# An image tower on one core: written orders per engine for the last chunk's chain, and other PSUM banks

**Profile.** One profiled execution on the slowest core, in us unless ns is written; L12 is line 12 of the kernel. 1 busy time (PEld: TensorE's weight loads), 2 busy tenths in 40 slices (PEclk: granted clock), 3 DMA queues, 4 the chain that ended last, 5 costly groups with the idle time before them and its releaser, 6 DMA issues.

```text
span 369.8 us, 7057 instructions
## 1 busy us (share of the span) xinstructions
PE 335.8 (91%) x1918; PEld 284.6 (77%) x1918; DVE 226.6 (61%) x461; ACT 209.2 (57%) x490; POOL 257.2 (70%) x272
## 2 busy tenths in 40 slices
PE   3999988999888574989999999999999999999994
PEld 2543445678776464779999999999999999999992
DVE  0224698767854235466766667666676666766665
ACT  1118875776452226356666666666666666666662
POOL 1000345867653125479999999999999999999992
PEclk9999999999686556999999999999999999999997
DMA  8920000000010101478656556456464665746202
GB/s 300 383 73 2 0 0 2 23 23 3 11 46 12 43 9 47 102 167 197 174 133 169 156 128 180 124 150 175 129 183 120 161 164 128 181 123 170 68 0 87
DMA packets 15599, 40.16 MB, mean 109 GB/s; under 512 B 2136, under 2 KB 11360, under 8 KB 15584
## 3 DMA queue, kind: packets, MB, share of 16 engines
q1 hardware_dynamic: 15584, 39.98, 39.4%
HBM read 38.76 MB, written 1.20 MB: 108 GB/s over the span
## 4 chain that ended last, share of the span: by engine, by line
PE 53%; issue 1%; DVE 1%; POOL 1%; POOLq 0%; ACT 0%; DVEq 0%
PE bank L551 18%; PE bank L542 12%; PE bank L544 12%; PE bank L543 11%; POOL hid L1054 1%; DVE xman L965 0%; POOLq L73 0%; DVE prod L944 0%; ACT hidh L774 0%; DVE hidl L950 0%; DVEq L73 0%; POOL wl L1013 0%; DVEq L943 0%; DVEq L949 0%; POOLq L1053 0%
## 5 line engine op out<-in xcount | busy, mean ns | idle before, releaser
L1054 POOL TENSOR_TENSOR hid<-prod,pat 128x392 f32<-128x392 f32 x128 | 144.2, 1145 | 17.9 <-DVE prod L944 14.1
L950 DVE TENSOR_TENSOR hidl<-hid,hidh 128x392 fp32r<-128x392 f32 x132 | 85.6, 649 | 75.8 <-ACT hidh L774 44.6
L774 ACT ACTIVATE hidh<-hid 128x392 fp32r<-128x392 f32 x132 | 69.8, 529 | 76.6 <-POOL hid L1054 76.5
L542 PE MATMUL bank<-x2h,wh 128*128 128x392 f32 x264 | 95.1, 360 | 9.8 <-POOL x2l L1027 5.1
L544 PE MATMUL bank<-x2h,wl 128*128 128x392 f32 x264 | 91.6, 347 | 0.0
L543 PE MATMUL bank<-x2l,wh 128*128 128x392 f32 x264 | 91.4, 346 | 0.0
L944 DVE TENSOR_TENSOR prod<-bank,act_g 128x392 f32<-128x392 f32 x132 | 73.9, 561 | 7.2 <-ACT act_g L768 7.1
L768 ACT ACTIVATE act_g<-bank 128x392 f32<-128x392 f32 x132 | 64.5, 489 | 6.8 <-PE bank L544 6.3
L542 PEld LDWEIGHTS bank<-x2h,wh 128*128 128x128 f32 x264 | 50.6, 192 | 16.5 <-issue 12.6
L543 PEld LDWEIGHTS bank<-x2l,wh 128*128 128x128 f32 x264 | 50.9, 193 | 0.0
L544 PEld LDWEIGHTS bank<-x2h,wl 128*128 128x128 f32 x264 | 50.7, 192 | 0.0
(11 more groups left out here) (125 smaller groups left out, 411.2 us busy)
## 6 DMA issues: line engine op xcount, KB each, us to landing
pat<-gate_scratch SPq DMA_DIRECT2D x60, 392.0 KB, 5.1
wraw<-experts SPq DMA_DIRECT2D x33, 192.0 KB, 2.3
pat<-patches SPq DMA_DIRECT2D x3, 1176.0 KB, 12.6
pat<-gate_scratch SPq DMA_DIRECT2D x16, 98.0 KB, 2.7
pat<-patches SPq DMA_DIRECT2D x2, 588.0 KB, 5.1
out<-xman SPq DMA_DIRECT2D x4, 196.0 KB, 2.1
wts<-weights SPq DMA_DIRECT2D x1, 691.0 KB, 7.0
cst<-consts SPq DMA_DIRECT2D x1, 520.5 KB, 7.4
```

The lines of the kernel that those rows point to most:

```text
L542: pe.matmul(b[:, 0:CW], wh[:, hs, a:a + P], x2h[:, c, :], start=True, stop=False)
L774: act.activation(hidh[:, slot, :], hid[:, s, :], ACT.Copy).then_inc(hidh_ready, 1)
L950: dve.tensor_tensor(hidl[:, slot, :], hid[:, s, :], hidh[:, slot, :].bitcast(F32), ALU.subtract).then_inc(hidl_ready, 1)
L1054: pool.tensor_tensor(hid[:, s, :], prod[:, s, :], gate, ALU.mult).then_inc(hid_ready, 1)
```

**Old kernel.**

| what | value |
|---|---|
| median of three runs | 371.12 us |
| the profiled execution's own time | 371.56 us |
| its span | 369.8 us |
| TensorE matmul busy over the span | 335.8 us (91%) |
| 120 to 126 us: TensorE busy, granted clock | 2.19 us, 0.50 |
| 138 to 144 us: TensorE busy, granted clock | 0.88 us, 0.71 |
| 180 to 260 us: TensorE busy, granted clock | 80.00 us, 1.00 |
| mean granted clock | 0.944 |

**Computes.**

```python
# 32 images of 49 patches, width 128: 1568 tokens
h = tokenizer(x)                                   # patch product, manifold term, layer norm, product
# attention, 8 heads of 16, a band added to the scores
xn = layernorm(h)
q, k, v = xn @ Wq.T + bq + ocr_bias, xn @ Wk.T + bk, xn @ Wv.T + bv
h = h + softmax(q @ k.T / 4 + band) @ v @ Wo.T + bo
# experts
x2 = layernorm(h)
logits = x2 @ router_w.T + bias
p6, i6 = top_k(softmax(logits), 6); p6 = p6 / (sum(p6) + 1e-9)
# an expert takes its first 294 tokens in order of position, the rest are dropped
for e in 64 experts: sparse += gate[e] * (silu(x2 @ wg[e].T) * (x2 @ wu[e].T)) @ wd[e].T
shared = mean of two such experts that take every token with gate 1
return h + shared + sparse
```

**Change tried.** The common list now ends with turn 15. After it every engine has its own list of calls. The chunk's projection, variance and spread use a tuple of banks, with bank 1 for the last chunk; the logits of chunk 2 go to bank 7, and the transposed gates of chunks 1 and 2 go to banks 4 and 7. The waits that guard the banks follow. The value rows of the last pair are taken by VectorE and not ScalarE, and the low half of the last chunk of x by VectorE and not GpSimd, with a semaphore of its own. From the fourth unit on, the units alternate between two pairs of banks for gate and up (before: from the sixth). The two steps are new functions; `silu`, `high`, `times_up` and `low` are called through small wrappers.

```diff
-        b_v, b_s, b_pT, b_o, b_proj = bank[1], bank[2:4], bank[4], bank[5:7], bank[7]
-        b_cen, b_var, b_logits = bank[0], b_proj, bank[0]
-
-        b_gT = (bank[7], bank[7], bank[1], bank[7])
+        b_v, b_s, b_pT, b_o = bank[1], bank[2:4], bank[4], bank[5:7]
+        b_cen, b_out, b_logits = bank[0], (bank[7], bank[7], bank[7], bank[1]), (bank[0], bank[0], bank[7], bank[0])
+
+        b_gT = (bank[7], bank[4], bank[7], bank[7])
...
+        for n in range(2, PAIRS):
             TURNS += [("fetch", n + 1), ("begin", n)] + MID.get(n, []) + [("end", n), ("normalise", n - 1)] + BEHIND.get(n, [])
-        TURNS += [("shift", 2), ("mark", 2), ("exp", 2), ("chosen", 2), ("residual", 3), ("centre", 3), ("silu", 0), ("times", 0), ("select", 2), ("scale", 2),
...
                 pe.wait_ge(oT_ready, TILES * (c + 1))
                 if c == 0:
                     pe.wait_ge(s_wo, 16 * 2 * HP)
+                elif c < 3:
+                    pe.wait_ge(norm_ready[2], c)
                 else:
-                    pe.wait_ge(norm_ready[2], c)
-                if c >= 2:
-                    pe.wait_ge(gT_ready, c - 1)
-                    pe.wait_ge(rank_ready, c - 1)
+                    pe.wait_ge(vimg_ready, PAIRS)
+                if c == 2:
+                    pe.wait_ge(gT_ready, 1)
+                    pe.wait_ge(rank_ready, 1)
                 for m in range(2):
                     for t in range(2):
 
-                        last = pe.matmul(b_proj[:, 0:CW].rearrange("p (u m q) -> p u m q", u=TILES, m=2)[:, :, m, :], wo[:, m, t * P:(t + 1) * P],
+                        last = pe.matmul(b_out[c][:, 0:CW].rearrange("p (u m q) -> p u m q", u=TILES, m=2)[:, :, m, :], wo[:, m, t * P:(t + 1) * P],
                                          oT[:, t, :, :], start=(t == 0), stop=(t == 1))
                 last.then_inc(proj_mm, 1)
 
...
-                if c:
+                if c == 3:
+                    pe.wait_ge(centred_ready, c)
+                elif c:
                     pe.wait_ge(logits_ready, c)
                 pe.matmul(b_cen[:, 0:CW], c_(C_CENTER, P), h2[:, chunk[c]], start=True, stop=True).then_inc(cen_mm[2], 1)
...
                 pe.wait_ge(centred_ready, c + 1)
-                pe.matmul(b_logits[0:PW, 0:TILES * E].rearrange("p (a b) -> p a b", a=TILES), c_(C_ONES, PW, 1), bcast(w(W_RBIAS, E, 1), 1, TILES),
+                if c == 2:
+                    pe.wait_ge(norm_ready[2], c + 1)
+                pe.matmul(b_logits[c][0:PW, 0:TILES * E].rearrange("p (a b) -> p a b", a=TILES), c_(C_ONES, PW, 1), bcast(w(W_RBIAS, E, 1), 1, TILES),
                           start=True, stop=False)
                 pe.wait_ge(norm_ready[2], c + 1)
                 for t in range(TILES):
-                    last = pe.matmul(b_logits[0:PW, t * E:(t + 1) * E], x2[:, c, t * PW:(t + 1) * PW], w(W_ROUTER, E),
+                    last = pe.matmul(b_logits[c][0:PW, t * E:(t + 1) * E], x2[:, c, t * PW:(t + 1) * PW], w(W_ROUTER, E),
                                      start=False, stop=(t == TILES - 1))
                 last.then_inc(logits_mm, 1)
...
             def gates_by_expert(c):
                 pe.wait_ge(gsel_ready, c + 1)
-                if c == 2:
-                    pe.wait_ge(vimg_ready, PAIRS)
+                if c == 0:
+                    pe.wait_ge(norm_ready[2], 2)
+                elif c == 1:
+                    pe.wait_ge(probsT_ready, PAIRS)
+                elif c == 2:
+                    pe.wait_ge(logits_ready, 3)
                 else:
-                    pe.wait_ge(norm_ready[2], min(c + 2, CH))
+                    pe.wait_ge(gT_ready, 3)
+                    pe.wait_ge(rank_ready, 3)
                 for t in range(TILES):
                     last = pe.transpose(b_gT[c][:, t * PW:(t + 1) * PW], gsel[:, c, t, :], c_(C_IDENT, PW, PW))
                 last.then_inc(gT_mm, 1)
...
-                pe.wait_ge(x2l_ready, c + 1)
-                if k == 5:
+                if c < CH - 1:
+                    pe.wait_ge(x2l_ready, c + 1)
+                else:
+                    pe.wait_ge(x2l_last_ready, 1)
+                if k == 3:
                     pe.wait_ge(logits_ready, CH)
-                    pe.wait_ge(gT_ready, 3)
-                    pe.wait_ge(rank_ready, 3)
                 elif k:
-                    pe.wait_ge(prod_ready, k if k <= 4 else k - 1)
-                gate_up(p, c, p, int(k > 4 and k % 2))
+                    pe.wait_ge(prod_ready, k if k <= 2 else k - 1)
+                gate_up(p, c, p, int(k > 2 and k % 2))
...
                 if c == 0:
                     pe.wait_ge(zeros_ready, 1)
-                    pe.wait_ge(probsT_ready, PAIRS)
+                    pe.wait_ge(gT_ready, 2)
+                    pe.wait_ge(rank_ready, 2)
                 elif c == 1:
...
             turns({"begin": begin, "end": end, "project": project_out, "centre": centre_out, "variance": variance_out, "spread": spread_out,
-                   "logits": router_logits, "gates": gates_by_expert, "gate_up": first_gate_up, "down": first_down, "sum": start_sum})
+                   "logits": router_logits, "gates": gates_by_expert})
+            first_gate_up(0)
+            variance_out(2)
+            weigh_values(13, 1)
+            transpose_probs(14, 0)
+            project_v(15, 1)
+            transpose_probs(15, 1)
+            weigh_values(14, 0)
+            spread_out(2)
+            weigh_values(15, 1)
+            project_out(3)
+            router_logits(2)
+            centre_out(3)
+            gates_by_expert(1)
+            variance_out(3)
+            first_gate_up(1)
+            for c in range(3):
+                start_sum(c)
+            spread_out(3)
+            first_down(0)
+            router_logits(3)
+            first_gate_up(2)
+            first_gate_up(3)
+            first_down(1)
+            gates_by_expert(2)
+            first_gate_up(4)
+            first_gate_up(5)
+            first_down(2)
+            gates_by_expert(3)
+            first_gate_up(6)
+            first_down(3)
+            start_sum(3)
+            first_gate_up(7)
+            first_down(4)
...
             turns({"begin": begin, "end": end, "centre": squares_out, "eps": deviation_out, "centred": take_centred, "upper": upper_x,
-                   "logits": take_logits, "exp": exponentials_logits, "gates": take_gT, "split_high": first_split,
-                   "silu": lambda k: silu(k, k % 2, int(k > 4 and k % 2), k < 2), "high": lambda k: high(k, k % 2, k % CH, k < CH),
-                   "split": second_split})
+                   "logits": take_logits, "exp": exponentials_logits, "gates": take_gT, "split_high": first_split})
+            exponentials_logits(1)
+            deviation_out(2)
+            take_oT(13, 1)
+            take_probsT(14, 0)
+            take_probsT(15, 1)
+            take_oT(14, 0)
+            take_centred(2)
+            take_oT(15, 1)
+            upper_x(2)
+            first_silu(0)
+            take_logits(2)
+            squares_out(3)
+            take_gT(1)
+            deviation_out(3)
+            first_high(0)
+            take_centred(3)
+            first_silu(1)
+            exponentials_logits(2)
+            take_logits(3)
+            upper_x(3)
+            exponentials_logits(3)
+            first_high(1)
+            first_silu(2)
+            first_silu(3)
+            take_gT(2)
+            first_high(2)
+            first_silu(4)
+            first_high(3)
+            first_silu(5)
+            second_split(2)
+            take_gT(3)
+            first_high(4)
+            first_silu(6)
+            first_high(5)
+            first_silu(7)
+            first_high(6)
...
-            turns({"begin": begin, "end": end, "residual": residual, "norm": norm_out, "highest": highest, "mark": mark, "scale": gate_scale, "admit": admit,
-                   "times": lambda k: times_up(k, k % 2, int(k > 4 and k % 2), k < 2), "low": lambda k: low(k, k % 2, k % CH, k < CH)})
+            def take_last_v():
+                dve.wait_ge(v_mm, PAIRS)
+                dve.wait_ge(o_mm, PAIRS - 2)
+                for m in range(2):
+                    last = dve.tensor_scalar(vimg[:, 1, :, :, m, :], b_v[0:PW, 0:P].rearrange("p (a b c) -> p a b c", a=HP, b=2),
+                                             c_(C_IMAGE + m, 1, PW), None, ALU.mult)
+                last.then_inc(vimg_ready, 1)
+
+            def lower_last_x():
+                dve.wait_ge(x2h_ready, CH)
+                dve.tensor_tensor(x2l[:, 3, :], x2[:, 3, :], x2h[:, 3, :].bitcast(F32), ALU.subtract).then_inc(x2l_last_ready, 1)
...
+            turns({"begin": begin, "end": end, "residual": residual, "norm": norm_out, "highest": highest, "mark": mark, "scale": gate_scale, "admit": admit})
+            sums(15, 1)
+            take_last_v()
+            norm_out(2)
+            gate_scale(1)
+            residual(3)
+            first_times(0)
```

(97 more changed lines are left out.)

**Outcome.** Change in run time: -3.8%.

The kernel with the change takes 357.14 us (median of four runs, 356.55 to 359.34); the kernel before 371.63 us (median of four, 370.41 to 373.66). The ratio is 0.9616, with an interval of 0.9556 to 0.9676. The profiled execution took 356.55 us, with a span of 354.8 us, 15.0 less than before.

The account below looks back on a forecast made before the run. TensorE sets the expert loop's time, but between about 105 and 160 us no engine is full and each waits for the last chunk's chain. Gains of 7 + 4.5 + 3 = 14.5 us gave 357 us, range 351.5 to 363.5.

Parts of the forecast that it names:

- Its mechanism: Between about 105 and 160 us no engine is full; earlier last logits and gates bring the expert loop earlier.
- Chain: Last chunk, projection to logits: about 7 of 21.25 us are waits behind silu, first units and transposed gates, counted as gain.
- the 2 us for ten handovers: In the last chunk's chain of about 14 us without waits, ten handovers at about 0.2 us add 2.
- Projection earlier: Last chunk's projection, freed from the running count, with GpSimd normalising the last pair first, starts at 112 to 113, 4.5 us earlier.
- Idle TensorE behind the logits: Of TensorE's 5.1 us idle before the fourth unit, 3 us go, as it no longer waits for the third unit's product.
- The trip of the last gates through memory: It stays and can take back a little, since the seventh and eighth units come to it sooner; no size given.
- The way to the other side: Fixed engine order blocks on a late step, gates stay late, extra unit before variance costs 2 us: 373 us; slower, chance 0.04.

**Why the prediction was right in its time, and wrong in two of its sizes.**

The prediction said 357 us and the kernel took 357.14, 0.9616 of the time before. Its mechanism held, but two of its sizes were off in opposite directions, and that they cancelled is luck.

The main cause of the gain of 14.5 us is the order in which the queues held the last chunk's chain of steps, and the chain's length from projection to logits shows it: 21.25 us before, 10.15 after. Putting just three matmul steps ahead of the units and gates they stood behind, in the kernel before and on TensorE alone, made the chain 15.75 us and the kernel 364.6 us. Letting the first unit's silu and product go earlier on the other engines instead, with TensorE's order untouched, made them 17.9 and 367.17 us. Putting two of TensorE's steps back in the kernel after made them 14.5 and 362.38 us. Other PSUM banks for the chain, in the old order, gave 370.71 us against 370.61, nothing. With the two steps that had moved to VectorE back on ScalarE and GpSimd, the kernel after took 358.1 us, so they carry a microsecond at most. Not every part was run by itself: the earlier projection and the units' second pair of banks were not.

- **Chain, 7 us predicted.** It was 11.1. The 7 us were to be waits behind other work, and of that about 6.9 came: 4.65 + 2.4 + 1.3 = 8.4 us in the trace before, 1.5 us after. What the prediction left out is the clock. It took the chain's matmuls at the length that they had at a granted clock of 0.54; at 1.00 they shrank from 8.94 to 1.59 + 0.88 + 0.85 + 1.13 + 0.91 = 5.36 us, 3.6 us more. The last 0.6 us are the matmuls of the logits' bias, which now run beside the norm. (The 7 us came out near by two errors: the 2 us for ten handovers were too much, as in the trace before only about 0.3 us stand outside the waits, and not all of the 8.4 us of waits went.) The clock was not varied by itself, and the order does not settle it: with the order of the kernel after and only the gates' stores changed, it fell to 0.50 from 120 to 123 us though TensorE had been busy without a gap for 4 us. How much of the 3.6 us the order brings stays open.
- **Projection earlier, 4.5 us predicted.** It started 7.4 us earlier in the two traces. But 2.1 of that stood already at chunk 2's centring (104.95 against 102.86 us), and the kernel before with three later steps moved, whose code up to there is the same, had it at 102.11 us. So about 5.3 us belong to the change, near the estimate; no run shows which part of the edit brings them.
- **Idle TensorE behind the logits, 3 us predicted.** The fourth unit started 5.1 us after the logits before and 1.0 after: 4.1 us. Before, it waited for the third unit's product (143.52 us); after, its second pair of banks lets it start at 121.06 us, ahead of the third unit's silu at 124.28. This part is not order alone, and no run took these banks away. With the third unit put back ahead of the logits the fourth still came 0.6 us behind them.
- **The trip of the last gates through memory "can take back a little".** This step failed in its size. The fourth unit started 22.6 us earlier and the span shrank by 15.0, so 7.6 us were given back. The gates now come later than the units that want them: GpSimd waited 7.7 us for two loads, and TensorE 5.3 us, in two waits, for the hidden rows behind them. With the gates of chunks 2 and 3 replaced by ones that were stored early, both waits were gone and the kernel took 350.30 us in the profiled execution against 356.55. So 6.3 of the 7.6 us are this trip and what hangs on it.
- **The way to the other side,** an engine that blocks on a late step in its fixed list, did not happen on the chain to the logits: the unit ahead of chunk 2's variance ran at 103.94 us, and the last projection was not held by it. It happened to the gates: VectorE took up chunk 2's running count at 129.75 us, behind a unit's product, with the transposed gates there since 127.21.

The sum of 14.5 us met the measured 14.5 because the terms before the fourth unit were too small by 8.1 us (22.6 against 14.5) and the term after it by 7.6; the 0.5 us left are between the two profiled spans (15.0) and the medians.

**What to carry to other kernels.**

When several in-order engines share one written order, find the chain that the next phase waits for and ask at each of its steps what stands ahead of it in that engine's queue, and what that waits for on another. Other buffers for the chain alone brought nothing here, while a queue still held the step. And before adding up gains, look for what becomes late next: here it was a memory trip that no unit had waited for.

**What the runs showed that I had not expected.**

A unit placed ahead of a waiting step came with more than its own matmuls at the full clock. With the second unit put back ahead of the variance and the third ahead of the logits, the logits ended 4.35 us later behind the projection, though the third unit's six matmuls are 1.1 us at the full clock and waited only 0.66 us: from 120 to 126 us the granted clock was 0.51. But the unit need not be what lowered it. With the order of the change whole and two chunks' gates stored early, the clock was 0.50 from 120 to 123 us, right behind 4 us in which TensorE was busy without a gap.

The clock also differed between executions of the same code. In turn 14, up to which the kernel before and the one with three later steps of TensorE moved are one and the same program, the first attention-score matmul took 0.63 us in the trace of the one and 0.40 us in that of the other.
